# V laid out expert by expert in memory: 2 KB runs in the loads of a group

### What does this kernel compute?

```python
x = x + gnn(layernorm(x), adj)            # mask @ x / degree, three linear layers, relu
z = layernorm(x)
dist = norm(z[:, None, :] - positions)    # 1354 x 128
attn = softmax(scales / (dist + 0.1))     # 1354 x 128
o = einsum('tn,td,nde->te', attn, z, V)   # V: 128 experts of 256 x 256
x = x + o @ out_W.T + out_b
```

### What does the change do?

V stands in memory expert by expert: row (n * 128 + p) holds the two rows of expert n that belong to partition p, 2 KB. A group is the same 768 KB of memory as before, contiguous as a whole; a partition now takes its part of it in three runs of 2 KB that lie 256 KB apart, where it took one run of 6 KB. The host's cut of V into groups goes. The tile in SBUF, the slots, the waits and all instructions of the other engines are as before.

```diff
             def group_rows(g):
 
-                return V[first(g) * P:first(g + 1) * P].rearrange("(p n) c -> p n c", p=P)
+                return V[first(g) * P:first(g + 1) * P].rearrange("(n p) c -> p n c", p=P)
...
-    V = laid(L0_ffn_value_weight).reshape(N, D // P, P, D).transpose(2, 0, 1, 3).reshape(P, N, -1)
-
-    cuts = [0, *range(AHEAD, N + 1, GROUP)]
-    V = laid(np.concatenate([V[:, a:b].reshape(P * (b - a), -1) for a, b in zip(cuts, cuts[1:])]))
+
+    V = laid(laid(L0_ffn_value_weight).reshape(N, D // P, P, D).transpose(0, 2, 1, 3).reshape(N * P, -1))
```

### What does the profiler show before the change?

How to read it: one execution, slowest core, us unless ns; L and a number is a source line. 1 busy time by engine, 2 the same in 40 slices (tenths; PEclk the granted TensorE clock), 3 DMA queues, 4 the chain that set the end, 5 groups by cost and what they waited for, 6 DMA issues and landing times.

```text
span 186.4 us, 3181 instructions; the slowest of 8 cores (184.3 to 186.4 us)
## 1 busy us (share of the span) xinstructions
PE 175.1 (94%) x1216; PEld 166.8 (89%) x1216; DVE 128.3 (69%) x244; ACT 115.1 (62%) x159; POOL 154.8 (83%) x63
## 2 busy tenths in 40 slices
PE   7599799899997999999999999999999999899991
PEld 7489665699996999999999999999999999799981
DVE  0568687976649998878686836947858785799020
ACT  3254726696545995687758757757867784882000
POOL 2354799589997799999999999999999999999000
PEclk9999999999999999999999999999999999999999
DMA  5999999999997999987899799899799898300001
GB/s 112 263 297 334 337 345 344 337 337 254 272 295 277 327 310 280 316 280 231 267 288 315 246 334 341 228 320 306 283 335 322 333 288 280 134 4 0 0 0 37
DMA packets 10800, 47.58 MB, mean 255 GB/s; under 512 B 1185, under 2 KB 1826, under 8 KB 10786
## 3 DMA queue, kind: packets, MB, share of 16 engines
q1 hardware_dynamic: 7906, 37.64, 60.3%
q10 hardware_dynamic: 2880, 9.75, 19.2%
HBM read 47.13 MB, written 0.26 MB: 254 GB/s over the span
## 4 chain that ended last, share of the span: by engine, by line
PE 55%; DMA 28%; DVE 9%; issue 3%; ACT 2%; SPq 1%; DVEq 0%; ACTq 0%
PE ps L825 33%; DMA v_raw<-V 16%; PE ps L827 14%; DMA v_raw<-x 6%; DMA attn_bc<-attn_rows 6%; DVE ps L656 2%; ACT u_parts L410 1%; DVE mask_sum L550 1%; PE ps L817 1%; DVE u_parts L665 1%; PE ps L779 1%; DVE ps L610 1%; PE ps L774 1%; PE ps L808 1%; PE ps L880 1%
## 5 line engine op out<-in xcount | busy, mean ns | idle before, releaser
L374 POOL TENSOR_TENSOR v_low<-v_raw,v_hi 128x1536 fp32r<-128x1536 f32 x42 | 145.5, 3496 | 4.9 <-ACT v_hi L388 4.8
L825 PE MATMUL ps<-u_parts,v_hi 128*128 128x340 f32 x504 | 135.7, 352 | 2.4 <-DVE u_parts L665 2.4
L827 PE MATMUL ps<-u_parts,v_low 128*128 128x170 f32 x504 | 121.4, 241 | 0.0
L825 PEld LDWEIGHTS ps<-u_parts,v_hi 128*128 128x128 f32 x504 | 94.6, 188 | 3.0 <-issue 2.9
L827 PEld LDWEIGHTS ps<-u_parts,v_low 128*128 128x128 f32 x504 | 96.2, 191 | 0.0
L388 ACT ACTIVATE v_hi<-v_raw 128x1536 fp32r<-128x1536 f32 x41 | 61.1, 1492 | 22.1 <-DMA v_raw<-V 22.0
L665 DVE TENSOR_TENSOR u_parts<-ps,u_parts 128x510 fp32r<-128x510 f32 x84 | 53.8, 682 | 27.4 <-ACT u_parts L410 26.6
L410 ACT ACTIVATE u_parts<-ps 128x510 fp32r<-128x510 f32 x84 | 45.5, 594 | 17.1 <-DVE ps L656 8.3
L656 DVE TENSOR_TENSOR ps<-attn_bc,ps 128x510 f32<-128x510 f32 x74 | 47.3, 686 | 2.6 <-DMA attn_bc<-attn_rows 2.6
L656 DVE TENSOR_TENSOR ps<-ps,zT 128x510 f32<-128x510 f32 x10 | 6.5, 691 | 3.0 <-PE ps L817 3.0
L721 PE MATMUL ps<-v_raw 128*128 128x170 f32 x44 | 7.7, 332 | 0.0
(11 more groups left out here) (97 smaller groups left out, 85.8 us busy)
## 6 DMA issues: line engine op xcount, KB each, us to landing
v_raw<-V SPq DMA_DIRECT2D x42, 768.0 KB, 24.8
attn_bc<-attn_rows ACTq DMA_DIRECT2D x18, 510.0 KB, 10.8
v_raw<-x SPq DMA_DIRECT2D x3, 384.0 KB, 8.9
v_raw<-W_nb_parts SPq DMA_DIRECT2D x1, 513.0 KB, 5.8
v_raw<-W_self_parts SPq DMA_DIRECT2D x1, 513.0 KB, 11.5
v_raw<-V SPq DMA_DIRECT2D x1, 512.0 KB, 15.5
v_raw<-adj_T SPq DMA_DIRECT2D x1, 510.0 KB, 10.5
v_raw<-adj_T SPq DMA_DIRECT2D x1, 425.0 KB, 8.3
```

What stands on the lines that cost most here:

```text
L374: nc.gpsimd.tensor_tensor(v_lo[:, g % LOW_SLOTS, 0:n].rearrange("p n k e -> p n (k e)"), v_raw[:, g % LOW_SLOTS, 0:n], v_hi[:, g % HIGH_SL ...
L825: nc.tensor.matmul(o_bank[e][:, 0:2 * R], v_hi[:, high, i, k, cols], parts.rearrange("p a r -> p (a r)"), start=begins, stop=False)
L827: return nc.tensor.matmul(o_bank[e][:, R:2 * R], v_lo[:, low, i, k, cols], parts[:, 0], start=False, stop=ends)
```

### How long did it take before?

| | before |
|---|---|
| time, median of 2 runs | 189.94 us (189.04 to 190.84) |
| the profiled execution, time / span of its slowest core | 188.2 us / 186.4 us |
| busy: TensorE, GpSimd, VectorE, ScalarE | 94%, 83%, 69%, 62% |
| queue q1 (SyncE: inputs and V): packets, MB, share of 16 engines | 7906, 37.64, 60.3% |
| queue q10 (ScalarE: spread attention): packets, MB, share | 2880, 9.75, 19.2% |
| load of V, 768 KB: median from issue to landing | 24.8 us |
| load of spread attention, 510 KB: median from issue to landing | 10.8 us |
| ScalarE idle ahead of the high parts, ended by loads of V | 22.0 us |
| chain of waits: TensorE, DMA, VectorE | 55%, 28%, 9% |

### What did the forecast say?

TensorE, GpSimd and DMA were taken to run at nearly the same pace, with V's loads on the path that sets the end. 189.9 us plus 2.6 (3 us more for V, part absorbed) gave 192.5 us, range 188 to 205.

### What happened to the run time?

The edit cost 3.2% of the run time.

The changed kernel takes 196.54 us (median of 11 runs, 194.47 to 200.26) beside 189.54 us for the kernel before (median of 10 runs, 188.84 to 191.15). The ratio is 1.0321, 95% interval 1.0273 to 1.0368: slower by 3.2%, which is 6.1 us of 189.54.

What follows compares the result with a forecast made beforehand.

Steps and rivals of the forecast that it cites:

- The loads of V lie on the path that sets the end: Longest piece of the chain of waits, 30.03 us up to 157 us, is one V load; lower DMA rate reaches end almost whole.
- The size of the rate's loss: V in 2 KB runs, at 342, 339 or 306 GB/s, needs 1 to 12 us more; 3 us expected.
- windows of about 1 us at the start: First load of x, 2 KB runs: 273 GB/s at 80.6% share; with longer runs mixed in, 336 at 109.7%.
- the tenth of DMA time that is idle: Idle DMA time in the long middle would absorb part of the 3 us, leaving 2.6 us in the sum.
- The second queue may win more turns: Spread attention's queue against shorter V packets: single landings move by a microsecond or two, total work stays.
- The other side, 202 us: If every 2 KB run has a fixed cost, as 306 GB/s would have it, the whole 12 us reach the end.
- The range and the chances: Whole kernel: 188 to 205 us; chances 0.05 faster by over 2%, 0.52 within 2%, 0.43 slower by over 2%.
- the second window: First load of x with longer runs mixed in: 336 GB/s at 109.7%, or 306 at full share; V needs 110 us.

### Why was the prediction wrong in its size?

The main cause is the number of runs. Cut into 2 KB pieces, V comes at a lower rate through DMA engines that were busy already: 324 GB/s instead of 343 where V is alone in the queue, and 285 instead of 296 in the long middle, and the kernel took 3.2% (2.7 to 3.7%) longer. With the old order of V in memory kept and only the runs cut, the kernel took 4.1% longer (3.6 to 4.6%) with 2 KB and 2.0% (1.2 to 2.7%) with 3 KB; with 1 KB runs, V in its plain order, it took 9.0% longer. Why a run costs an engine what it does was not found: loaded without the rest of the kernel, V in 2 KB runs took only 1.7 to 2.9% longer than in 6 KB runs; inside the kernel, by the two rates with V alone, it is 5.9%.

- **The loads of V lie on the path that sets the end, and a lower rate reaches the end almost whole: right.** From 20 to 157 us the cores moved 1.66 MB less, 5.8 us at the rate of the long middle, and 6.1 us were measured. The path is the one the profile of before showed with smaller numbers: ScalarE waited 36.2 us for V instead of 22.0 (core 4), and TensorE 6.2 us for u instead of 2.4.
- **The size of the rate's loss: wrong, and this is the step that failed.** The prediction took two rates for 2 KB runs from windows of about 1 us at the start, in which the first load of x runs on one core: 339 GB/s, which costs V 1 us, and 306 GB/s, which costs 12. It leaned on the first and put 3 us into the sum, a size that neither window gives. Measured over all of V, 33.6 MB at 324 instead of 343 GB/s are 103.7 instead of 98.0 us, 5.7 us. The windows were no measurement of a rate: in the first one the eight cores show 253 to 392 GB/s in the trace before and 196 to 380 after, though the change does not touch what runs there. The prediction had named the two as starting transients, and still preferred the one that was close to no change.
- **Part of it, 0.4 us, would be absorbed by the tenth of DMA time that is idle: wrong.** The DMA share from 42 to 157 us is 0.92 after as before, as the mean of the cores. The idle part stayed idle; it was no reserve.
- **The second queue may win more turns, without changing the total: nothing speaks against it.** On core 4 the loads of spread attention landed after 9.4 us instead of 10.8 (median), on every core earlier than before, and the bytes are the same. Who won which turn was not read.
- **The other side, 202 us, if every run has a fixed cost: its price was about twice what was measured, and its form is borne out only in part.** The measured 195.6 us (189.54 x 1.0321) lie a third of the way from the forecast to it. A partition's 6 KB take one, two or five more runs with 3, 2 or 1 KB, and the kernel took 2.0, 3.2 to 4.1 and 9.0% longer, nearly in proportion. But a fixed cost would also show on every core without the rest of the kernel, and with 2 KB it did not.
- **The range and the chances.** The time lies in the range of 188 to 205 us, and the forecast of 192.5 us has the right sign, but it carries 2.6 us of the 6.1, and more weight was put on a change within 2% (0.52) than on a loss above it (0.43). That the range holds the time is luck in part: its upper end rests on the second window, which was no better a measurement than the first.

Three other explanations of the loss fell. It is not the order of the addresses: 4 KB more between the experts left the time at 3.4% above before, and the old order with 2 KB runs lost no less (4.1%). It is not that SyncE is held while it issues a load (3.0 us instead of 0.33) and has fewer loads under way: the kernel before, held to five loads at a time, took 0.999 of its time (0.996 to 1.002). It is not the TensorE clock: core 5 had a higher mean clock after (1.000, before 0.991) and still took 193.6 us instead of 185.6.

The Trainium skill, "DMA: Bandwidth & Descriptors", section "Why small descriptors are slow (HBM only)", states a fixed overhead of about 3 cycles of the DMA engine's bus for each packet, beside one cycle for every 32 bytes. By that, as an estimate, three runs of 2 KB take 3 x (64 + 3) = 201 cycles where one of 6 KB takes 192 + 3 = 195, 3.1% more; the descriptor bytes that the section also names are left out. The direction agrees with the kernels, the size does not: V alone in the queue took 343 / 324 = 1.06 of its time in the kernel. Loaded without the rest of the kernel it took 1.017 to 1.029 on the mean of the cores, and no longer at all on two of the eight cores (337 GB/s with both lengths on core 5).

### What carries over to other kernels?

When the chain of waits runs through loads that lie behind others in their queue, the length of the runs counts beside the bytes (here 3.2% of the time with the bytes unchanged): lay out weights so that a partition's part of a load is one run, and do not count on idle DMA share to absorb a lower rate. A rate for a shape of load is to be read from a long stretch and over all cores; a microsecond at the start, on one core, gave anything from 196 to 392 GB/s here. Where no row shows the shape, the honest sum is the bounds that the rows give (here 1 to 12 us), with the loss in the middle and not at the kind end.

### What did the runs show of the hardware that was not expected?

- The time that SyncE is held by an issue grows with the number of runs, not in proportion: at the median 0.33 us for 128 runs, 2.5 for 256, 3.0 for 384 and 3.5 for 768 (core 4 of four kernels). No run shows that it cost time here.
- Loads without the rest of the kernel run at different rates on different cores of a chip: on one chip, beside a second queue, cores 0, 2, 4 and 6 moved 247 to 254 GB/s with 2 KB runs, and cores 1, 3, 5 and 7 moved 310 to 318. On another chip it was cores 0, 3, 4 and 7 that were slow, 244 to 264 against 302 to 316. Inside the kernels no such gap shows: from 20 to 42 us all eight cores moved 341 to 346 GB/s with 6 KB runs and 315 to 328 with 2 KB runs.
- Runs that lie 256 KB apart cost no more than runs 260 KB apart: 1.032 and 1.034 of the time before.
